# The fifth path of a low-rank product in four column groups of TensorE

## The edit

The four matmuls of the fifth path become sixteen. For each of the four pieces of the contraction, four matmuls of 64 tokens each go to four column groups of 32 (tile positions 0, 32, 64 and 96): group t takes tokens 64t to 64t+63 and writes rows 32t to 32t+31, columns 0 to 63 of the bank's right half. The tanh of the fifth path becomes four instructions of 32 x 64, each from one group's rows back to rows 0 to 31 of zx. What is computed stays the same.

```diff
                 group(ps[:, 0:C], [(wx1[:, c, 0:P], mix[0][:, c, :]) for c in range(KC)])
-                group(ps[0:RLO, C:2 * C], [(wx1[:, c, P:P + RLO], mix[0][:, c, :]) for c in range(KC)]).then_inc(done, 1)
+                for c in range(KC):
+                    for t in range(4):
+                        last = mm(ps[RLO * t:RLO * t + RLO, C:C + C // 4], wx1[:, c, P:P + RLO],
+                                  mix[0][:, c, C // 4 * t:C // 4 * t + C // 4], start=(c == 0), stop=(c == KC - 1),
+                                  tile_position=(0, RLO * t))
+                last.then_inc(done, 1)
...
-                for path in PATHS:
-                    k = PATH_N[path]
-                    r = RLO * (k % 4)
-                    ins = f(zx[r:r + RLO, k, :], ps[r:r + RLO, C * (k // 4):C * (k // 4) + C], ACT.Tanh)
+                for path in PATHS[0:4]:
+                    r = RLO * PATH_N[path]
+                    ins = f(zx[r:r + RLO, PATH_N[path], :], ps[r:r + RLO, 0:C], ACT.Tanh)
                     if path == "k":
                         ins.then_inc(s["ztanh"], 1)
+                for t in range(4):
+                    ins = f(zx[0:RLO, PATH_N["g"], C // 4 * t:C // 4 * t + C // 4],
+                            ps[RLO * t:RLO * t + RLO, C:C + C // 4], ACT.Tanh)
                 ins.then_inc(free, 1)
```

## What the kernel has to compute

```python
RLO = 32
delta = jnp.pad(x[:, :-1], ((0, 0), (1, 0), (0, 0))) - x
z = jnp.tanh((x + delta * mu_x) @ Wx1).reshape(Bn, Ln, 5, RLO)      # Wx1: 512 x 160
mus = jnp.einsum('blnr,nrd->blnd', z, Wx2)
mr, mw, mk, mv, mg = (mus[:, :, i] for i in range(5))
r = (x + delta * mr) @ Wr
...
g = (x + delta * mg) @ Wg
```

## Where the time went without the edit

| | before |
|---|---|
| median of three runs | 1211.95 us |
| the profiled execution: its own time | 1218.99 us |
| the profiled execution: its span | 1216.9 us |
| mean granted TensorE clock | 0.954 of full speed |
| PE busy | 1070.3 us (88%) |
| PE weight loads busy | 635.1 us (52%) |
| VectorE busy | 910.3 us (75%) |
| ScalarE busy | 554.5 us (46%) |
| GpSimd busy | 316.1 us (26%) |
| chain that ended last | PE 59%, DVE 22%, issue 8%, ACT 6%, DMA 2%, POOL 2% |

### Its profile

One profiled execution on the slowest core, in us unless ns is written; L12 is line 12 of the kernel. 1 busy time (PEld: TensorE's weight loads), 2 busy tenths in 40 slices (PEclk: granted clock), 3 DMA queues, 4 the chain that ended last, 5 costly groups with the idle time before them and its releaser, 6 DMA issues.

```text
span 1216.9 us, 15268 instructions
## 1 busy us (share of the span) xinstructions
PE 1070.3 (88%) x4984; PEld 635.1 (52%) x5014; DVE 910.3 (75%) x1536; ACT 554.5 (46%) x1249; POOL 316.1 (26%) x216
## 2 busy tenths in 40 slices
PE   6998975564899999999999999999999999979785
PEld 3556432352347644763476347634773477335444
DVE  3366765557878987889779877987798778856774
ACT  2211224440546354645464546454645465456454
POOL 0115200132420352035213521352135213501000
PEclk9898997686999999999999999999999999989998
DMA  9676883353320342034203520352035103422000
GB/s 372 241 196 168 261 267 132 114 193 71 103 87 13 91 124 87 10 89 131 87 1 87 139 87 1 79 146 87 1 73 152 70 1 92 135 69 69 1 18 18
DMA packets 64579, 126.63 MB, mean 104 GB/s; under 512 B 6385, under 2 KB 39409, under 8 KB 60017
## 3 DMA queue, kind: packets, MB, share of 16 engines
q1 hardware_dynamic: 62480, 110.92, 30.8%
q10 hardware_dynamic: 2016, 14.68, 3.5%
HBM read 71.05 MB, written 20.97 MB: 76 GB/s over the span
## 4 chain that ended last, share of the span: by engine, by line
PE 59%; DVE 22%; issue 8%; ACT 6%; DMA 2%; POOL 2%; SPq 0%; DVEq 0%; ACTq 0%; POOLq 0%
PE bank L470 33%; PE bank L709 4%; DVE work L1516 4%; PE bank L570 4%; PE bank L755 3%; DVE work L1644 3%; PE bank L520 2%; PE bank L630 2%; PE bank L512 2%; DVE work L1643 2%; PE bank L497 2%; ACT work L993 2%; DVE st L1653 1%; POOL work L1919 1%; DVE work L1444 1%
## 5 line engine op out<-in xcount | busy, mean ns | idle before, releaser
L470 PE MATMUL bank<-work,wp 128*128 128x256 f32 (+2 forms) x960 | 226.1, 390 | 6.6 <-DVE work L1444 4.2
L470 PEld LDWEIGHTS bank<-work,wp 128*128 128x128 f32 (+2 forms) x960 | 173.6, 185 | 52.4 <-issue 18.0
L470 PE MATMUL bank<-wf,work 128*128 128x512 bf16 (+1 forms) x770 | 185.2, 391 | 14.3 <-issue 7.1
L1905 POOL TENSOR_TENSOR work<-work 128x1024 f32<-128x1024 f32 x62 | 151.1, 2442 | 129.9 <-DMA work<-work 129.9
L1516 DVE TENSOR_TENSOR_SCAN work<-bank,work 128x256 f32<-128x256 f32 x248 | 166.0, 733 | 16.7 <-POOL work L1905 10.2
L1896 POOL TENSOR_TENSOR work<-work 128x512 f32<-128x512 f32 x64 | 69.6, 1107 | 413.7 <-DVE work L1471 413.7
L470 PEld LDWEIGHTS bank<-wf,work 128*128 128x128 bf16 (+1 forms) x800 | 79.1, 103 | 115.2 <-issue 18.4
L709 PE MATMUL bank<-gv,work 128*128 128x512 f32 x256 | 120.9, 611 | 4.5 <-DMA gv<-v_scratch 2.2
L470 PE MATMUL bank<-gv,work 128*128 128x512 f32 x256 | 116.8, 600 | 0.7 <-ACT work L1099 0.6
L1108 ACT ACTIVATE work<-bank,st 128x64 f32<-128x64 f32 x256 | 76.2, 323 | 75.2 <-DVE st L1577 74.9
L570 PE MATMUL bank<-zx,wp 32*128 32x256 f32 x320 | 67.5, 401 | 16.9 <-DVE work L1471 15.8
(11 more groups left out here) (148 smaller groups left out, 1556.4 us busy)
## 6 DMA issues: line engine op xcount, KB each, us to landing
work<-work SPq DMA_DIRECT2D x248, 128.0 KB, 2.5
gv<-g_scratch SPq DMA_DIRECT2D x16, 1024.0 KB, 7.7
wf<-in_pairs SPq DMA_DIRECT2D x8, 1792.0 KB, 8.9
gv<-v_scratch ACTq DMA_DIRECT2D x14, 1024.0 KB, 5.1
v_scratch<-wf SPq DMA_DIRECT2D x64, 128.0 KB, 2.8
g_scratch<-gv SPq DMA_DIRECT2D x8, 1024.0 KB, 10.7
work<-in_ffn SPq DMA_DIRECT2D x6, 1088.0 KB, 7.3
work<-in_ffn SPq DMA_DIRECT2D x3, 1920.0 KB, 7.1
```

What stands on the lines that cost most here:

```text
L470: last = mm(dst, l, r, start=(n == 0), stop=(n == len(pairs_) - 1), **kw)
L1905: g.tensor_tensor(kv, kv, kT[:, m, :].unsqueeze(1).to_broadcast([P, 4, C]), ALU.mult).then_inc(s["kv_ready"], 1)
```

## Timing with the edit

The edit hardly moved the run time (+0.28%).

The changed kernel took 1215.95 us (median of 20 runs, 1211.94 to 1219.0) against 1211.79 us (20 runs, 1210.29 to 1219.43): a ratio of 1.0028 with a 95% interval of 1.0017 to 1.0039, slower. Timed again twice beside the kernel before, on two other occasions, its ratio was 1.0008 (0.9991 to 1.0026) and 1.0013 (0.9999 to 1.0027).

What follows compares the result with a forecast made beforehand. TensorE was taken to bound most of the kernel, but not where most low-rank products stand. Of 1.4 us saved in two early turns about half should reach the end: 1211.95 - 0.7 = 1211.2 us, range 1208.8 to 1213.6 us.

Steps and rivals of the forecast that it cites:

- The shorter product gains a little in the first two chunks: First two chunks, product on the chain: 0.7 us saved in each, 1.4 us in all, about half reaching the end.
- In the six late turns a shorter product only lengthens TensorE's idle time, which costs nothing: Six late turns, TensorE waiting for GpSimd's gating multiply: a shorter fifth path only lengthens idle time, giving 0.
- The products of w and k don't see the longer tanh: Behind the tanh: ScalarE's 0.5 us more is unseen, since these products wait only for the first two tanh.
- The prediction's strongest way to end slower: Six turns, tanh delaying the gate product through L1131: 0.5 us each, 1214.3 us; chance of slower by over 0.2%: 0.12.
- The prediction's bound: Fifth path's 32 new instructions of 64 tokens: at most 0.64 + 3 x 0.36 = 1.7 us, put at 1.1 us.

Runs made afterwards that it cites:

- the whole change with the filler: Changed kernel plus three 32 x 256 matmuls behind the product's release in the six late turns; median 1213.11 us, ratio 1.0018 against the kernel before.

## Review

### Why the prediction was wrong

It said 1211.2 us, no change that counts; measured were 1215.95 us in 20 runs, and 0.8 and 2.2 us over before in the means of two further timings of 12. "At equal clock" below means: with the part of the time that goes with the run's mean granted TensorE clock, about 0.75 us for a thousandth, taken out by a straight-line fit over 175 runs.

- **The shorter product gains a little in the first two chunks: right, and more than said.** The product's fifth path was put at 1.1 us instead of 1.8 us; it takes 0.63 us. A kernel with the column groups and the old single tanh is 1.5 +/- 0.5 us faster at equal clock, where 0.7 us was forecast. In the change itself the longer tanh stand on the chain of the first chunk too (the k product's rest starts 0.04 us behind the last of them), which the forecast left out.
- **In the six late turns a shorter product only lengthens TensorE's idle time, which costs nothing: this is the step that failed.** The idle time grew as said, from 0.5 to 1.8 us in each. But TensorE's clock did not stay as it was, and the sum had no term for it: over two further timings it was worth about 1.3 us. In the traces 6 of 30 waits of 1.8 us were followed by 3.4 us at 1.2 GHz, none of 30 waits of 0.5 us, and such a stretch made its turn 1.5 to 1.8 us longer (123.44 us against 121.74 us). The kernel before has them as well, behind another wait of 1.86 us, for VectorE (one in its two traces, three in the ten traces of all kernels); the change adds six waits of that length to five. Leaving out three of the fifth path's four matmuls, with no column groups and the old tanh, took the mean granted clock from 0.9572 to 0.9520 and cost 2.1 +/- 0.9 us in the mean. A prediction that books idle time at nought holds the clock fixed.
- **The products of w and k don't see the longer tanh: this failed too.** They wait for the first two tanh only to start. The second half of the k product goes to the very PSUM bank that all the tanh read, so it waits for the last. Four tanh out of four row groups take 0.88 us, as said, and the w and k products 2.13 us instead of 1.93 us. In each of three traces two of the late turns are 0.35 us longer, and the one between them up to 0.4 us: about 1.1 us in all. Of the 0.35 us, 0.20 us are the k product's wait; the other 0.15 us also came in a kernel in which four tanh of the same rows left the w and k products as short as before (turns of 122.37 us instead of 122.22 us), by a way that stays open. The prediction's strongest way to end slower was that the longer tanh delay the gate product through the ScalarE copy behind them, for 3 us. It named the right engine; but the gate product still starts 0.16 us behind the w and k products, as before, so it was these that held it up, and the late turns lost 1.1 us and not 3 us.

**The main cause** of the slower time is the lower granted clock of TensorE that the shorter product brings; the tanh's cost of about 1.1 us uses up what the shorter product gains. Over the two further timings the changed kernel had a clock lower by 0.0018 +/- 0.0006, which at about 0.75 us a thousandth is 1.3 us; it was equal to the kernel before at equal clock (+0.1 +/- 0.4 us: the product's gain against the tanh's cost), and 1.4 +/- 0.6 us longer in sum. That a lighter product lowers the clock is shown by two ways of lightening it without the longer tanh: column groups (by 0.0037) and matmuls left out (by 0.0052). By the traces one stretch of 3.4 us of half clock is 0.0014 of the mean clock (an estimate, half of 3.4 us over 1212 us), and each of three traces of the changed kernel has one behind a longer wait. The Trainium skill, "TensorE: Matmul & The Clock Gate", Part 1, section "What's actually happening", says that the throttled state is the default and activity releases it. The direction measured here agrees: with three matmuls left out the mean clock went from 0.9572 to 0.9520.

**What stays open** is where the clock is lost. With useless matmuls in the late waits none of these waits was followed by half clock in two kernels' traces, but the mean clock came back only in part (0.0013 and 0.0011 more, each within noise), and the whole change with the filler was no faster than without. The kernel with the column groups and the old tanh lost 0.0037 of clock, yet its one trace, at 0.950, has no stretch behind a late wait. So the late waits are shown as a place of the loss, not as the only one. Every trace also has some 80 to 90 us of half clock in its first 330 us and some 20 to 30 us behind 1050 us; in these ten traces neither goes with the kernel, and what a shorter product does to them was not tried. The first timing's 4 us is explained in part only: its changed kernel had the lowest clock of the three timings, 0.9532, but its runs of before have no clock on record. If they stood at the 0.9560 to 0.9572 of the other occasions, the clock was worth 2.1 to 3.0 us (an estimate) of the 3.4 us between the means.

### What to carry to other kernels

Work taken from TensorE pays only where TensorE sets the pace; in front of a wait on another engine it becomes idle time, and idle time can cost clock, which the busy work behind it pays. Before relying on a semaphore that frees the first half of a stage, look up which bank the second half writes. Where single executions scatter by more than the effect, compare turns of the traces that repeat, and the run times at equal granted clock.

### What the runs showed of the hardware

- 32 matmuls with their weight loads, 32 columns by 64 tokens in float32 over four column groups, take 0.63 us in all, some 20 ns each. The prediction's bound, from matmuls of 256 tokens at 45 ns each, was 1.7 us.
- Four tanh of 32 x 64 take 0.52 us when all read rows 0 to 31 of the bank, and 0.88 us when each reads another group of 32 rows; all write rows 0 to 31. The second way they follow one another at 0.22 us. Whether the change of rows read or the difference from the rows written does it, no run here shows.
- Behind TensorE's wait for GpSimd the granted clock fell to 1.2 GHz for 3.4 us in 6 cases of 30 where the wait was 1.8 us, and in none of 30 where it was 0.5 us; behind the waits of 1.5 to 1.9 us for VectorE in 3 of 50. Which turn is hit differs from run to run.
